# Results of two experts summed onto a base held in PSUM, in a block of time mixing and routed experts on one Trainium2 core

## The chip, the cores and the metric

The kernel runs on one core of one Trainium2 chip. The metric is the device time of one execution in microseconds (us), lower is better. Before the change three runs took 371.23, 371.76 and 371.91 us; the median is 371.76. One further execution was run under the hardware profiler. All rows below are of that one, and times "at" some us count from the start of its span.

## What is computed

`x` has 4 sequences of 1024 tokens with 128 channels, 4096 tokens in all. Two layers follow each other, each of them added to its input and normalised (mean and variance over the 128 channels, no gain or bias):

```python
x = layernorm(x + attention(x))          # a linear scan over time
x = layernorm(x + ffn(x))
# ffn, per token; two experts of eight are chosen
return x + shared_out + routed_out       # routed_out: two expert results, weighted
```

The final layer norm of `x + (x + shared_out + routed_out)` needs, for each token, one row that is known early (`base`, which holds `x` and half of the shared experts' sum, the common factor of two being taken out of the norm) and two rows that the routed experts deliver.

## The kernel before

**Tiling.** The tokens are cut into 8 chunks of 512 (`CHUNKS`), a chunk into 4 tiles of 128 tokens (`TILES`), with tokens on the partitions. `base` lies in SBUF as 128 partitions x 32 tiles x 128 channels in float32.

**Stages.** First a loop over the chunks does the time mixing, the first norm, the shared experts and the routing. It writes each token's row, twice, to a table in memory that is sorted by expert (GpSimd, L1382). Then 39 units of 256 sorted rows (`UNITS`) are run through their expert: transposes (L512), first layer (`unit_fc`, L527), a gelu on ScalarE (L684), a split into two half-precision parts on VectorE (L1268, L1270), second layer (`unit_proj`, L543), and a copy out of PSUM times the token's weight (`unit_y`, L692). GpSimd scatters a unit's result rows to memory, to the place of their token (`put_results`, L1414). Last comes the tail, and the change lies in it alone.

**The tail.** Every engine runs its own list of instructions in the order written. Semaphores connect the lists, there is no planner.
- SyncE (SP) waits for all scatters (L381), then issues eight loads of 512 KB, one per chunk, which bring a chunk's two result rows per token into SBUF as `yl[k]` (L383, semaphore `yl_in[k]`). `yl` takes the place of the routed weights, which are no longer needed. After that SP waits, chunk by chunk, until all four tiles are finished, and stores the chunk (L387).
- Chunk 0 is special: VectorE adds its two results onto `base` (`add_first`, L1326, L1328).
- For chunks 1 to 7 TensorE forms the sum of the two results with the identity matrix as weights, into one of four PSUM banks (`sum_results`, L603). A float32 matmul of 512 columns appears in the trace as two matmul instructions, so a chunk is four. Before the sums TensorE waits for the last gelu (L607).
- VectorE adds that sum to `base` in SBUF (`add_results`, L1300) and takes the statistics of the four tiles (`final_stats`, L1305).
- The chunks are normalised in three groups, `FINAL = ((0, 3), (3, 6), (6, 8))`. `final_norm` calls `moments` (L856 to L866) and `rsqrt` (L881 to L896), a chain of small operations of which each waits for the one before. `between` is a list of pieces of other work, one issued after each of the first links. The chain ends with `f_rstd` (L892) and `f_shift` (L895). So the adds and statistics of chunks 3 and 4 are issued inside group 0's chain, those of 6 and 7 inside group 1's.
- The finish, row x rstd + shift per tile, is shared between ScalarE (L773, the first `FIN_ACT[k]` tiles of a chunk) and VectorE (L1320, the others).

The PSUM banks were used by the units before: 0 to 3 by the first layer, 4 and 5 by the transposes, 6 and 7 by the second layer.

Of the kernel before, what the change touches and what calls it, by code (L numbers as in the profile page):

```python
# [6 lines left out]
ALU = mybir.AluOpType  # L7
ACT = mybir.ActivationFunctionType
# [7 lines left out]
B, T, C = 4, 1024, 128  # L16
TOKENS = B * T
CH = 512
TILES = CH // P
CHUNKS = TOKENS // CH  # L20
# [4 lines left out]
TOP_K = 2  # L25
# [4 lines left out]
UH = UT // P  # L30
# [3 lines left out]
UNITS = (TOP_K * TOKENS + E * (UT - 1)) // UT  # L34
# [7 lines left out]
YR = 4  # L42
HR = 2
BATCH = 2
MR = 16
FINAL = ((0, 3), (3, 6), (6, 8))
EXPERT_BITS = E.bit_length() - 1
# [21 lines left out]
LN = 2 * TILES * max(b - a for a, b in FINAL)  # L69


def build(nc, xT, w_att, vecs, w_sh, w_rt, cent, bias, kf, kh, kid, out):
    ctx = ExitStack()
    with ctx:
        def sb(name, shape, dt=F32):
            return ctx.enter_context(nc.sbuf_tensor(name, shape, dt))

        def sem(name):
            return ctx.enter_context(nc.semaphore(name))
# [8 lines left out]
        ident = consts[:, K_ID:K_ID + P]  # L88
# [36 lines left out]
        bst = sb("bst", [P, LN, 6])  # L125
        ln_m, ln_d, ln_s, ln_q, ln_e, var_e, root, rs_a, rs_b, rstd, shift = (
            sb(name, [P, LN]) for name in ("ln_m", "ln_d", "ln_s", "ln_q", "ln_e", "var_e", "root", "rs_a", "rs_b", "rstd", "shift"))
        f_rstd = [sb(f"f_rstd{i}", [P, LN]) for i in range(len(FINAL))]
        f_shift = [sb(f"f_shift{i}", [P, LN]) for i in range(len(FINAL))]
        x1 = [sb(f"x1_{i}", [P, TILES, C]) for i in range(2)]  # L130
        base = sb("base", [P, NT, C])
# [47 lines left out]
        xs_h = xs.rearrange("p r k c -> p (r k c)").bitcast(F16).rearrange("p (r k c) -> p r k c", k=UH, c=2 * ROW)  # L179
        second = sb("second", [P, MR, UH])  # L180
        unit_id = sb("unit_id", [P, MR, UH], I32)
        unit_z = sb("unit_z", [P, MR, UH])
        weight = sb("weight", [P, MR, UH])
        ys = [sb(f"ys{i}", [P, UH, C]) for i in range(YR)]
# [11 lines left out]
        yl = [late[:, k, :, :] for k in range(CHUNKS)]  # L196

        ps = ctx.enter_context(nc.psum_tensor("ps", [P, 8, 512], F32))
# [8 lines left out]
        FCU = [ps[:, i * 2:(i + 1) * 2, :].rearrange("p a n -> p (a n)") for i in range(2)]  # L207
        TRU = [ps[:, 4 + i, 0:UT].bitcast(F16).rearrange("p (s n) -> p s n", s=2) for i in range(2)]
        YU = [ps[:, 6 + i, 0:UH * C] for i in range(2)]
        SUM = [ps[:, i, :] for i in range(4)]  # L210


        consts_in = sem("consts_in")
# [70 lines left out]
        sums_ready = sem("sums_ready")  # L284
# [6 lines left out]
        u_xt = sem("u_xt")  # L291
# [5 lines left out]
        u_ys = [sem(f"u_ys{k}") for k in range(UH)]  # L297
        y_out = [sem(f"y_out{i}") for i in range(YR)]
        yl_in = [sem(f"yl_in{i}") for i in range(CHUNKS)]
        first_done = sem("first_done")  # L300
        total_done = sem("total_done")
        f_bst = sem("f_bst")
        f_mv = sem("f_mv")
# [3 lines left out]
        fin_dve = [sem(f"fin_dve{k}") for k in range(CHUNKS)]  # L307
# [9 lines left out]
        def _(sp):  # L317
# [43 lines left out]
            def load_unit(n):  # L361

                r = sp.value_load(unit_row[0:1, n:n + 1], min_val=0, max_val=DUMP)
                if n >= XR:
                    sp.wait_ge(u_turned, n - XR + 1)
                    sp.wait_ge(u_meta, (n - XR) // BATCH + 1)
                    sp.wait_ge(u_ids, (n - XR) // BATCH + 1)
                sp.dma_start(xs[:, n % XR, :, :], sorted_x[bass.ds(r, UT), :].rearrange("(k p) c -> p k c", p=P)).then_inc(xs_in[n % XR], 16)
# [15 lines left out]
            for k in range(CHUNKS):  # L384
                sp.wait_ge(fin_act[k], FIN_ACT[k])
                sp.wait_ge(fin_dve[k], TILES - FIN_ACT[k])
                sp.dma_start(out_v[k], base[:, k * TILES:(k + 1) * TILES, :]).then_inc(stored, 16)  # L387
# [4 lines left out]
        def _(pe):  # L392
# [88 lines left out]
            def last_step(q):  # L481

                route(q)
                shared_fc(q, 0)
                shared_fc(q, 1)
                pe.wait_ge(table_ready, 1)
                words = expert_words(0)
                first = words[0] & (E - 1)
                unit_turn(0)
                shared_proj(q, 0)  # L490
                shared_fc(q, 2)
                shared_proj(q, 1)
                shared_fc(q, 3)
                pe.wait_ge(w_low, E)
                unit_fc(0, first)
                for f in range(2, SF - 1):
                    shared_proj(q, f)
                    if f + 2 < SF:
                        shared_fc(q, f + 2)
                    if f == 4:  # L500
                        rank(q)
                unit_turn(1)
                shared_proj(q, SF - 1)
                return words, first
# [65 lines left out]
            words, first = last_step(LAST1)  # L570
# [9 lines left out]
            for n in range(UNITS + 2):  # L580
                g = int(n >= GU[0])
# [3 lines left out]
                if 0 < n < UNITS:  # L585
                    i = n - OFF[g]
# [7 lines left out]
                if n >= 2:  # L594
                    unit_proj(n - 2, e.pop(n - 2))

            def sum_results(k):

                pe.wait_ge(yl_in[k], 16)
                if k > 4:  # L600
                    pe.wait_ge(total_done, k - 3)
                for i in range(TOP_K):
                    mm = nc.tensor.matmul(SUM[k % 4].rearrange("p (t d) -> p t d", d=C), ident, yl[k][:, :, i * C:(i + 1) * C],  # L603
                                          start=(i == 0), stop=(i == TOP_K - 1))
                mm.then_inc(sums_ready, 1)

            pe.wait_ge(u_hid, UNITS * 2)  # L607
            for k in range(1, CHUNKS):
                sum_results(k)

# [2 lines left out]
        def _(act):  # L613
# [72 lines left out]
            def unit_y(n):  # L686
                act.wait_ge(u_y, n + 1)
                act.wait_ge(u_meta, n // BATCH + 1)
                if n >= YR:
                    act.wait_ge(y_out[n % YR], n // YR * 16 * UH)  # L690
                for k in range(UH):
                    ins = nc.scalar.activation(ys[n % YR][:, k, :], YU[n % 2][:, k * C:(k + 1) * C], ACT.Copy,  # L692
                                               scale=weight[:, n % MR, k:k + 1])
                    ins.then_inc(u_ys[k], 1)
# [72 lines left out]
            def finish(g, k):  # L767

                act.wait_ge(f_norm, g * 2 + 2)
                for t in range(FIN_ACT[k]):  # L770
                    j = (k - FINAL[g][0]) * TILES + t
                    row = base[:, k * TILES + t, :]
                    nc.scalar.activation(row, row, ACT.Identity, bias=f_shift[g][:, j:j + 1],  # L773
                                         scale=f_rstd[g][:, j:j + 1]).then_inc(fin_act[k], 1)

            for g in range(len(FINAL)):
# [5 lines left out]
        def _(dve):  # L782
            v = nc.vector
# [489 lines left out]
            def unit_meta(q):  # L1273

                units = range(q * BATCH, min((q + 1) * BATCH, UNITS))
                for n in units:
                    dve.wait_ge(xs_in[n % XR], (n // XR + 1) * 16)
                w = len(units)
                to = slice(units[0] % MR, units[0] % MR + w)
                token, first, share, step_ = (xs[:, units[0] % XR:units[0] % XR + w, :, C + i] for i in range(4))  # L1280
# [8 lines left out]
            for n in range(1, UNITS + 1):  # L1289
                if (n - 1) % BATCH == 0:  # L1290
                    unit_meta((n - 1) // BATCH)
                unit_split(n - 1)
                if n <= 12:
                    late(n - 1)

            def add_results(k):

                dve.wait_ge(sums_ready, k)
                rows_k = base[:, k * TILES:(k + 1) * TILES, :]
                v.tensor_tensor(rows_k, SUM[k % 4].rearrange("p (t d) -> p t d", d=C), rows_k, ALU.add).then_inc(total_done, 1)  # L1300

            def final_stats(g, k):
                dve.wait_ge(total_done, k + 1)
                for t in range(TILES):
                    v.bn_stats(bst[:, g % 2 * (LN // 2) + (k - FINAL[g][0]) * TILES + t, :], base[:, k * TILES + t, :]).then_inc(f_bst, 1)  # L1305

            def final_norm(g, between):
                w = (FINAL[g][1] - FINAL[g][0]) * TILES
                if g > 0:
                    dve.wait_ge(f_norm, g * 2)  # L1310
                moments(g, w, EPS / 4, f_bst, FINAL[g][1] * TILES, f_mv, g % 2 * (LN // 2))
                rsqrt(g, w, f_mv, f_rs, f_norm, f_rstd[g], f_shift[g], between)

            def finish(g, k):

                dve.wait_ge(f_norm, g * 2 + 2)
                for t in range(FIN_ACT[k], TILES):
                    j = (k - FINAL[g][0]) * TILES + t
                    row = base[:, k * TILES + t, :]
                    v.tensor_scalar(row, row, f_rstd[g][:, j:j + 1], f_shift[g][:, j:j + 1], ALU.mult, ALU.add).then_inc(fin_dve[k], 1)  # L1320

            def add_first():

# [5 lines left out]

            add_first()  # L1330
            final_stats(0, 0)
            for k in range(1, FINAL[0][1]):
                add_results(k)
                final_stats(0, k)
            final_norm(0, [lambda: add_results(3), lambda: final_stats(1, 3), lambda: add_results(4), lambda: final_stats(1, 4)])
            for k in range(FINAL[1][0] + 2, FINAL[1][1]):
                add_results(k)
                final_stats(1, k)
            final_norm(1, [lambda: add_results(6), lambda: final_stats(2, 6), lambda: add_results(7), lambda: final_stats(2, 7)])
            final_norm(2, [lambda: finish(1, 5)])  # L1340
            for k in range(*FINAL[2]):
                finish(2, k)


        @block.gpsimd
# [75 lines left out]


PREP_K, PREP_MIX, PREP_ALL = 7, 11, 18
FIN_ACT = [4, 4, 4, 4, 4, 3, 2, 1]


# ---- launch: one core; the host only lays data out
# [44 lines left out]
```

## Time and profile before

| | us |
|---|---|
| median of three runs | 371.76 |
| the profiled execution | 373.83 |
| its span, first to last instruction | 371.6 |
| VectorE busy in it | 300.0 |
| TensorE busy in it | 308.3 |
| ScalarE busy in it | 218.7 |

How to read it: the span is what the rows of the trace add up to; the 2.2 us by which the profiled execution is longer lie around it. Busy shares are averages over stages with different limits, so what a change in the tail can be worth is read from the tail: who waits for whom there, and at which of its two clock levels TensorE runs. A matmul's recorded duration includes the time in which the next one already runs, so a stream of them is timed from start to start.

### The profile page before, as it was taken

The numbers are of one execution on the slowest core, as the hardware profiler recorded it, in microseconds if no ns is written. First come the engines' busy times: TensorE is split into PE (matmuls) and PEld (weight loads), VectorE is DVE, ScalarE is ACT, GpSimd is POOL, SyncE is SP. The second block draws the span as 40 slices with busy tenths as digits, with TensorE's granted clock in tenths as the row PEclk, the third lists the DMA queues.
The fourth block names the chain that finished last, engine by engine and source line by source line (L and its number), as shares of the span: only waits on it lengthen the run. The fifth ranks groups of instructions, "written<-read, shape, count | busy, mean of one in ns | idle before, by whom it ended". The sixth has DMA issues, their size and how long they took to land.

```text
span 371.6 us, 9123 instructions
## 1 busy us (share of the span) xinstructions
PE 308.3 (83%) x2788; PEld 237.0 (64%) x2788; DVE 300.0 (81%) x960; ACT 218.7 (59%) x408; POOL 176.2 (47%) x197
## 2 busy tenths in 40 slices
PE   3656998999989989897886989999899999961950
PEld 1232683766737657376565779999799999950410
DVE  2899999999999998998894378998788788842594
ACT  1606558486485765857625557777677767740055
POOL 0020114562555625546176367777677777771000
PEclk9986999999999999998998999999999999995795
DMA  7302012030220402201004247325433321106824
GB/s 224 130 0 86 2 28 88 15 116 15 60 86 8 121 15 57 86 9 36 15 32 118 59 123 157 94 60 127 109 86 84 90 63 56 42 19 193 261 78 149
DMA packets 29545, 29.72 MB, mean 80 GB/s; under 512 B 4396, under 2 KB 25133, under 8 KB 29376
## 3 DMA queue, kind: packets, MB, share of 16 engines
q1 hardware_dynamic: 24960, 20.66, 20.7%
q0 software_dynamic: 4544, 8.54, 7.0%
q8 instruction: 23, 0.38, 0.4%
q14 instruction: 18, 0.15, 0.2%
HBM read 17.34 MB, written 12.75 MB: 81 GB/s over the span
## 4 chain that ended last, share of the span: by engine, by line
DVE 43%; PE 39%; issue 6%; POOL 4%; ACT 4%; DMA 3%; POOLq 1%; DVEq 0%; SPq 0%; ACTq 0%
PE ps L543 14%; PE ps L527 14%; DVE inverse L846 4%; DVE state L796 3%; DVE state L824 3%; DVE state L815 3%; PE ps L512 2%; POOL ap_ L1358 2%; PE ps L440 2%; DVE bst L901 2%; PE ps L603 2%; POOL num L1364 2%; PE ps L431 2%; DVE both L838 2%; DVE aq L828 1%
## 5 line engine op out<-in xcount | busy, mean ns | idle before, releaser
L1414 POOL DMA_INDIRECT routed_y<-ys,unit_id x78 | 81.6, 1046 | 28.1 <-issue 24.7
L440 PEld LDWEIGHTS ps<-sh_raw,hid 128*128 128x128 f32 x512 | 65.9, 194 | 14.6 <-ACT hid L670 6.0
L1382 POOL DMA_INDIRECT sorted_x<-rows,slot x64 | 63.4, 990 | 17.7 <-issue 15.3
L440 PE MATMUL ps<-sh_raw,hid 128*128 128x128 f32 x512 | 68.6, 280 | 3.4 <-ACT hid L670 3.4
L670 ACT ACTIVATE hid<-ps 128x512 f32<-128x512 f32 x64 | 37.5, 597 | 37.8 <-PE ps L431 37.7
L527 PE MATMUL ps<-ux,rt_w 128*128 128x256 f16 x468 | 57.5, 273 | 0.0
L543 PE MATMUL ps<-rt_w,hid_h 128*128 x624 | 56.9, 219 | 0.2
L1270 DVE SCALAR_TENSOR_TENSOR hid_l<-hid,hid_h 128x512 f16<-128x512 f32 x78 | 54.4, 698 | 2.7
L543 PE MATMUL ps<-rt_w,hid_l 128*128 x312 | 54.4, 219 | 0.0
L431 PE MATMUL ps<-x1t,sh_w 128*128 128x512 f16 x192 | 51.2, 382 | 0.0
L543 PEld LDWEIGHTS ps<-rt_w,hid_h 128*128 128x128 f16 x624 | 49.6, 98 | 1.6 <-issue 0.5
L527 PEld LDWEIGHTS ps<-ux,rt_w 128*128 x468 | 43.9, 98 | 5.1
L684 ACT ACTIVATE hid<-ps 128x512 f32<-128x512 f32 x78 | 44.5, 602 | 0.5 <-PE ps L527 0.2
L1268 DVE TENSOR_SCALAR hid_h<-hid 128x512 f16<-128x512 f32 x78 | 34.3, 440 | 12.9 <-ACT hid L684 11.8
L1358 POOL TENSOR_TENSOR ap_<-expd,state 128x512 f32<-128x512 f32 x8 | 8.7, 1086 | 72.8 <-DVE both L838 72.8
L692 ACT ACTIVATE ys<-ps,weight 128x128 f32<-128x128 f32 x78 | 24.4, 364 | 29.8 <-PE ps L543 29.8
L395 PE MATMUL ps<-xt,att_w 128*128 128x512 f32 x48 | 28.6, 679 | 12.6 <-DMA xt<-in_xT 9.7
L543 PEld LDWEIGHTS ps<-rt_w,hid_l 128*128 128x128 f16 x312 | 30.5, 98 | 0.0
L846 DVE RECIPROCAL inverse<-both 128x256 f32<-128x256 f32 x16 | 28.0, 1749 | 0.2
L396 PE MATMUL ps<-xt,att_w 128*128 128x512 f32 x48 | 26.7, 641 | 0.0
L773 ACT ACTIVATE base<-base,f_shift,f_rstd 128x128 f32<-128x128 f32 x26 | 10.2, 479 | 25.8 <-DVE f_shift L895 25.8
L676 ACT ACTIVATE ux<-ps 128x512 f16<-128x512 f16 x39 | 23.3, 597 | 2.4 <-PE ps L512 1.5
(163 smaller groups left out, 492.6 us busy)
## 6 DMA issues: line engine op xcount, KB each, us to landing
xs<-sorted_x SPq DMA_DIRECT2D x39, 132.0 KB, 2.5
stage<-in_w_rt SPq DMA_DIRECT2D x8, 512.0 KB, 3.5
rt_w<-routed_y SPq DMA_DIRECT2D x8, 512.0 KB, 7.4
xt<-in_xT SPq DMA_DIRECT2D x8, 256.5 KB, 3.3
out<-base SPq DMA_DIRECT2D x8, 256.0 KB, 2.3
routed_y<-ys,unit_id POOLq DMA_INDIRECT x78
sorted_x<-pad SPq DMA_DIRECT2D x9, 132.0 KB
sh_raw<-in_w_sh SPq DMA_DIRECT2D x1, 1024.0 KB, 6.3
```

The lines of the kernel that those rows point to most:

```text
L395: nc.tensor.matmul(bank, att_w[:, i, 0, :], xt[c.par][:, 1:CH + 1], start=True, stop=False)
L431: mm = nc.tensor.matmul(FCB[f % 2], sh_w[:, w, f * P:(f + 1) * P], x1t[c.par][:, s, :], start=(i == 0), stop=(i == 2))
L440: mm = nc.tensor.matmul(Y[:, t * C:(t + 1) * C], HID[f % 4][:, t * P:(t + 1) * P], sh_raw[:, 1, f * P:(f + 1) * P], start=(f == 0 and t == ...
L527: mm = nc.tensor.matmul(FCU[n % 2][:, f * UT:(f + 1) * UT], w, ux[n % 2][:, s, :], start=(f % 2 == 0 and i == 0), stop=(i == 2), skip_grou ...
L543: mm = nc.tensor.matmul(YU[n % 2][:, k * C:(k + 1) * C], h[s], w[a], start=(f == 0 and k == 0 and i == 0), stop=(f == FC - 1 and i == 2), ...
L670: nc.scalar.activation(HID[f % 4], FCB[f % 2], ACT.Gelu, scale=1.0 / (SW * SX)).then_inc(hid_done, 1)
L684: nc.scalar.activation(uhid[n % 2][:, part], FCU[n % 2][:, part], ACT.Gelu, scale=1.0 / (SW * SX)).then_inc(u_hid, 1)
L846: v.reciprocal(inverse[:, half], both[:, half]).then_inc(inverse_done, 1)
L1268: v.tensor_scalar(hid_h[n % HR][:, part], uhid[n % 2][:, part], SH, None, ALU.mult).then_inc(u_hidh, 1)
L1270: v.scalar_tensor_tensor(out=hid_l[n % HR][:, part], in0=uhid[n % 2][:, part], scalar=SH, in1=hid_h[n % HR][:, part], op0=ALU.mult, op1=AL ...
L1382: g_.indirect_dma_start(sorted_x, bass.IndirectOffsetOnAxis(ap=slot[c.par][:, k, t:t + 1].bitcast(U32), axis=0), rows[c.par][:, t, :], Non ...
L1414: g_.indirect_dma_start(routed_y, bass.IndirectOffsetOnAxis(ap=unit_id[:, n % MR, k:k + 1].bitcast(U32), axis=0), ys[n % YR][:, k, :], Non ...
```

## The change

The base of chunks 1 to 7 is written into PSUM by TensorE (identity times `base`, `base_first`), one bank per chunk, before the wait for the readback. The results are accumulated onto it with `start=False`. For chunks 2, 4 and 6 VectorE first adds the two results in SBUF (`add_pair`, semaphore `pair_done`), and TensorE accumulates one matmul instead of two. VectorE's add of sum and `base` is gone; statistics and finish of chunks 1 to 7 read PSUM. The lists of pieces that are issued inside the three chains change, and the finish is divided anew: chunks 5 and 7 by VectorE alone, all others by ScalarE alone.

```diff
...
+PAIRS = (2, 4, 6)
...
-        SUM = [ps[:, i, :] for i in range(4)]
+        SUM = [ps[:, k, :] for k in range(CHUNKS)]
...
+        pair_done = sem("pair_done")
...
+            def base_first(k):
+                nc.tensor.matmul(SUM[k].rearrange("p (t d) -> p t d", d=C), ident, base[:, k * TILES:(k + 1) * TILES, :],
+                                 start=True, stop=False, skip_group_check=True)
             def sum_results(k):
                 pe.wait_ge(yl_in[k], 16)
-                if k > 4:
-                    pe.wait_ge(total_done, k - 3)
-                for i in range(TOP_K):
-                    mm = nc.tensor.matmul(SUM[k % 4].rearrange("p (t d) -> p t d", d=C), ident, yl[k][:, :, i * C:(i + 1) * C],
-                                          start=(i == 0), stop=(i == TOP_K - 1))
+                if k in PAIRS:
+                    pe.wait_ge(pair_done, PAIRS.index(k) + 1)
+                for i in range(1 if k in PAIRS else TOP_K):
+                    mm = nc.tensor.matmul(SUM[k].rearrange("p (t d) -> p t d", d=C), ident, yl[k][:, :, i * C:(i + 1) * C],
+                                          start=False, stop=(i == TOP_K - 1 or k in PAIRS), skip_group_check=True)
                 mm.then_inc(sums_ready, 1)
             pe.wait_ge(u_hid, UNITS * 2)
+            pe.wait_ge(u_xt, UNITS)
+            for k in range(1, CHUNKS - 2):
+                base_first(k)
+            for i in (1, 0):
+                for k in range(UH):
+                    pe.wait_ge(u_ys[k], UNITS - i)
+                base_first(CHUNKS - 2 + i)
             for k in range(1, CHUNKS):
                 sum_results(k)
...
                 for t in range(FIN_ACT[k]):
-                    nc.scalar.activation(row, row, ACT.Identity, bias=f_shift[g][:, j:j + 1],
+                    nc.scalar.activation(row, row if k == 0 else SUM[k][:, t * C:(t + 1) * C], ACT.Identity, bias=f_shift[g][:, j:j + 1],
...
-            def add_results(k):
-
-                dve.wait_ge(sums_ready, k)
-                rows_k = base[:, k * TILES:(k + 1) * TILES, :]
-                v.tensor_tensor(rows_k, SUM[k % 4].rearrange("p (t d) -> p t d", d=C), rows_k, ALU.add).then_inc(total_done, 1)
+            def add_pair(k):
+                dve.wait_ge(yl_in[k], 16)
+                first, second_ = (yl[k][:, :, i * C:(i + 1) * C] for i in range(TOP_K))
+                v.tensor_tensor(first, first, second_, ALU.add).then_inc(pair_done, 1)
             def final_stats(g, k):
-                dve.wait_ge(total_done, k + 1)
+                if k == 0:
+                    dve.wait_ge(total_done, 1)
+                else:
+                    dve.wait_ge(sums_ready, k)
-                    v.bn_stats(bst[:, g % 2 * (LN // 2) + (k - FINAL[g][0]) * TILES + t, :], base[:, k * TILES + t, :]).then_inc(f_bst, 1)
+                    total = base[:, t, :] if k == 0 else SUM[k][:, t * C:(t + 1) * C]
+                    v.bn_stats(bst[:, g % 2 * (LN // 2) + (k - FINAL[g][0]) * TILES + t, :], total).then_inc(f_bst, 1)
...
-            def finish(g, k):
+            def finish(g, k, tiles=range(TILES)):
                 dve.wait_ge(f_norm, g * 2 + 2)
-                for t in range(FIN_ACT[k], TILES):
+                for t in tiles:
-                    v.tensor_scalar(row, row, f_rstd[g][:, j:j + 1], f_shift[g][:, j:j + 1], ALU.mult, ALU.add).then_inc(fin_dve[k], 1)
+                    v.tensor_scalar(row, row if k == 0 else SUM[k][:, t * C:(t + 1) * C], f_rstd[g][:, j:j + 1], f_shift[g][:, j:j + 1], ALU.mult, ALU.add).then_inc(fin_dve[k], 1)
             def add_first():
...
             add_first()
             final_stats(0, 0)
-            for k in range(1, FINAL[0][1]):
-                add_results(k)
-                final_stats(0, k)
-            final_norm(0, [lambda: add_results(3), lambda: final_stats(1, 3), lambda: add_results(4), lambda: final_stats(1, 4)])
-            for k in range(FINAL[1][0] + 2, FINAL[1][1]):
-                add_results(k)
-                final_stats(1, k)
-            final_norm(1, [lambda: add_results(6), lambda: final_stats(2, 6), lambda: add_results(7), lambda: final_stats(2, 7)])
-            final_norm(2, [lambda: finish(1, 5)])
-            for k in range(*FINAL[2]):
-                finish(2, k)
+            add_pair(2)
+            final_stats(0, 1)
+            final_stats(0, 2)
+            final_norm(0, [lambda: add_pair(4), lambda: final_stats(1, 3), lambda: final_stats(1, 4)])
+            add_pair(6)
+            final_stats(1, 5)
+            final_norm(1, [lambda: final_stats(2, 6)])
+            final_stats(2, 7)
+            final_norm(2, [lambda t=t: finish(1, 5, [t]) for t in range(TILES)])
+            finish(2, 7)
...
-FIN_ACT = [4, 4, 4, 4, 4, 3, 2, 1]
+FIN_ACT = [4, 4, 4, 4, 4, 0, 4, 0]
```

## Rows read from the trace of the kernel before

**Rows 1.** The head of the page.
```profile
span 371.6 us, 9123 instructions
```

**Rows 2.** Chain that ended last, from 331 us: start, us, what.
```profile
331.00 0.46 PE ps L543 x8
...
342.49 6.64 PE ps L603 x8
...
349.15 0.70 DVE base L1300
...
349.87 0.88 DVE bst L1305 x4
```

**Rows 3.** Busy time by windows: us, busy by engine (count), granted clock, DMA.
```profile
331.50:334.70 3.20, 0.00 (x0) 0.00 (x0) 0.00 (x0) 0.61 (x2) 2.29 (x4) 1.00 0.01 0
334.90:342.40 7.50, 0.00 (x0) 0.00 (x0) 1.47 (x3) 0.00 (x0) 0.76 (x1) 0.50 0.61 178
342.50:348.40 5.90, 5.90 (x7) 2.48 (x8) 2.25 (x9) 0.00 (x0) 0.00 (x0) 0.50 1.09 348
348.50:357.70 9.20, 9.19 (x22) 3.80 (x20) 8.11 (x39) 1.77 (x5) 0.00 (x0) 1.00 0.26 81
357.80:362.00 4.20, 0.00 (x0) 0.00 (x0) 4.05 (x21) 2.85 (x8) 0.00 (x0) 1.00 0.49 154
362.20:371.50 9.30, 0.00 (x0) 0.00 (x0) 4.20 (x24) 5.49 (x14) 0.00 (x0) 0.50 0.49 151
```

**Rows 4.** Line L603 (the sums): ns min/median/max, first and last start.
```profile
L603 PE MATMUL ps<-rt_w,consts x28: 592/592/1190, 342.5 to 357.1; 128*128 128x512 f32 x28
```

**Rows 5.** Line L383 (the readback), and its time to landing.
```profile
L383 SPq DMA_DIRECT2D rt_w<-routed_y x8: 371/552/1417, 336.9 to 342.5; - x8
...
DMA to landing us min/median/max: 3.9/7.4/8.9
```

**Rows 6.** Timeline of VectorE in the tail: start, us, engine, line.
```profile
346.27 0.69 DVE L1300 TENSOR_TENSOR base<-ps,base 128x512 f32<-128x512 f32 x1 [3.09 <-PE ps L603]
...
350.78 0.18 DVE L857 TENSOR_TENSOR ln_d<-bst 128x12 f32<-128x12 f32 x1
...
351.54 0.17 DVE L881 TENSOR_SCALAR root<-var_e 128x12 int32<-128x12 int32 x1
...
352.23 0.16 DVE L884 TENSOR_TENSOR rs_a<-root 128x12 f32<-128x12 f32 x1
...
353.13 0.15 DVE L885 SCALAR_TENSOR_TENSOR rs_b<-rs_a,var_e 128x12 f32<-128x12 f32 x1
...
354.71 0.15 DVE L888 TENSOR_TENSOR rs_a<-root 128x12 f32<-128x12 f32 x1
...
355.72 0.17 DVE L895 SCALAR_TENSOR_TENSOR f_shift<-ln_m,f_rstd 128x12 f32<-128x12 f32 x1
...
363.37 0.17 DVE L881 TENSOR_SCALAR root<-var_e 128x8 int32<-128x8 int32 x1
...
363.70 0.16 DVE L884 TENSOR_TENSOR rs_a<-root 128x8 f32<-128x8 f32 x1
...
365.31 0.17 DVE L895 SCALAR_TENSOR_TENSOR f_shift<-ln_m,f_rstd 128x8 f32<-128x8 f32 x1
```

**Rows 7.** Timeline of ScalarE: the finish, and a normalisation out of PSUM.
```profile
362.64 5.49 ACT L773 ACTIVATE base<-base,f_shift,f_rstd 128x128 f32<-128x128 f32 x14 [1.99 <-DVE f_shift L895]
...
196.22 1.51 ACT L649 ACTIVATE x<-ps,shift,rstd 128x128 f32<-128x128 f32 x4 [0.42 <-DVE shift L895]
```

**Rows 8.** VectorE's groups by form: busy us, mean ns.
```profile
L901 DVE BATCH_NORM_STATS2 bst<-ps 128x6 f32<-128x128 f32 x32 | 7.1, 283 | 0.0
L1305 DVE BATCH_NORM_STATS2 bst<-base 128x6 f32<-128x128 f32 x32 | 7.0, 280 | 0.1
...
L1241 DVE TENSOR_SCALAR w_row<-w_row,neg_w 128x512 f32<-128x512 f32 x1 | 0.5, 485 | 0.0
```

**Rows 9.** Line L387 (the stores): ns, first and last start.
```profile
L387 SPq DMA_DIRECT2D out<-base x8: 372/372/503, 357.6 to 368.2; - x8
```

## The prediction

> **What bounds the kernel now.** I read the page's head first: one execution spans 371.6 us [rows 1]. The next view is the chain of waits, cut to its end. It leaves the last expert matmul at 331.46, passes through a stretch in which no engine computes (results go to memory and are read back), enters TensorE at 342.49, and from 349.15 on it is VectorE, then ScalarE, to the end [rows 2]. So the changed lines are on the path from 342.49, and TensorE has 11.0 us with nothing to do just before.
>
> The windows show the clock. It is still 1.00 (2.4 GHz) up to 334.7, some 3.2 us after the last matmul, and 0.50 (1.2 GHz) from 334.9; the sums run at 0.50 for their first 5.9 us, without a pause, and at 1.00 from 348.5. After the last sum it stays 1.00 for another 4.2 us of idleness, to 362, and is then 0.50 again [rows 3]. One result of `ident` times 512 columns is two passes: seven start in 5.9 us at the low level (I reckon with 0.85 each), 22 in 9.2 us at the high one (0.43 each) [rows 3]. A sum of one chunk (four passes) is therefore 3.4 us or 1.7 us.
>
> The readback: eight loads, issued from 336.9 to 342.5. The first lands 3.9 us after its issue (340.8), the last 8.9 us (351.4), so one chunk every 1.5 us: chunk 1 at 342.35, 2 at 343.85, 4 at 346.9, 6 at 349.9 [rows 5].
>
> **The change, part by part.**
>
> *Seeds.* Seven matmuls of `ident` and `base`, 14 passes at 0.43, are 6.0 us: from 331.46 to 337.5, hidden by the 11.0 us [rows 2, 3]. They wait for ScalarE's last two result copies, which lie beside them, and what is queued behind them, chunk 1's sum, cannot start before 342.49 anyway. Even if all 14 ran at 0.85 they would end at 343.4, costing 0.9. SP's and POOL's queues get and lose nothing: 8 loads and 8 stores as before. Price: nothing.
>
> *Chunk 1 and the clock.* Between the seeds and 342.49 lie 5.0 us without a matmul. The clock fell after 3.2 us of that kind in one place and after a little over 4.2 in another [rows 3], so I take it to be low again when chunk 1 is summed, and to rise where it rose before, since chunks 1, 2 and 3 still run without a pause up to 349.8. Chunk 1's sum is ready at 346.25, as now [rows 6].
>
> *Chunk 2.* VectorE adds its two results in place, 0.7 us after 343.85, idle time today (it waits until 346.27 [rows 6]). TensorE then needs two passes where it needed four: ready at 346.25 + 1.7 = 347.95, not 349.13. VectorE's add of `base` (0.70, from 349.15 [rows 2]) is gone too, so the statistics of chunk 2 start at 348.0 and not at 349.87. **Minus 1.9.**
>
> *First normalisation.* Statistics 0.9 (349.87 to 350.78 [rows 2, 6]), moments 0.76 (350.78 to 351.54), so the root link comes at 349.65. A link of the chain costs 0.2 alone, 0.69 with an add behind it, 0.90 with statistics [rows 6]. Before, two adds and two statistics lay there: 3.17 from the root link to L888 (351.54 to 354.71). Now it is the add of chunk 4 (0.69), statistics of 3 (0.90) and of 4 (0.8), and a plain link: 2.6. But a wait is new: chunk 4's matmul is released by that add, at 350.43, and takes 0.1 to start, 0.43 to its second pass and 0.6 [rows 4] to its result, 351.55, while VectorE is ready at 351.25. So 0.3 of waiting; chunks 5 to 7 are queued behind it on TensorE, and none is late by it. L888 comes at 352.55, `f_shift` 1.0 later at 353.55 (355.72 before). **Minus 0.3.**
>
> *Second normalisation.* From one `f_shift` to the next VectorE took 6.7 us (355.72 to 362.44, which is 0.2 before ScalarE's start [rows 7]). Now: add of 6 0.7, statistics of 5 0.98 (0.88 [rows 2] and 0.1 to the next operation), moments 0.76, root link with statistics of 6 0.90, three links 0.6, five more 1.0: 4.95, `f_shift` at 358.5. Chunk 6's matmul (released at 354.35, ready 355.4) and chunk 7's (four passes, ready 357.1) are in time. **Minus 1.8.**
>
> *Third normalisation.* It took 2.9 (362.44 to 365.3 [rows 6, 7]). Statistics of chunk 7 now stand ahead of it (0.98), then moments 0.76, four links with one finished tile of chunk 5 each at 0.33 (363.37 to 363.70 [rows 6]), 1.0 to the end: 4.05, at 362.55. **Plus 1.2.**
>
> *Tail.* ScalarE's 14 tiles from 362.64 ended the kernel's work, with the last store at 368.2 [rows 7, 9]. Now it has 8 tiles from 358.7 (0.39 each, done 361.8, before it is needed) and then chunk 6's four from PSUM, which took 1.51 elsewhere [rows 7]: 362.75 to 364.3; the stores of 6 and 7 leave at 364.4 and 364.9. VectorE's four tiles of chunk 7 end at 363.9, beside that. 2.35 us from `f_shift` to the last store instead of 2.9. **Minus 0.6.** The 3.4 us behind the last store stay [rows 1, 9].
>
> *Reading PSUM.* Statistics cost 283 ns from PSUM and 280 from SBUF [rows 8]: nothing. VectorE's two-scalar finish is not seen with PSUM. Lower bound: as from SBUF. Upper: 512 columns with one SBUF input take 485 ns [rows 8], an operation that also reads PSUM 690 [rows 6], 0.05 per 128 columns, 0.2 for the four on the path. I take nothing, as the nearest row, the statistics, shows nothing.
> The Trainium skill (VectorE: DVE Perf Modes, "Why PSUM operands drop a tier") says that a float32 `tensor_scalar` goes at double rate from SBUF only; by an estimate from that page it is 0.067 us per tile, and the sum would come out 0.27 smaller. No row here shows it.
>
> **Sum:** -1.9 - 0.3 - 1.8 + 1.2 - 0.6 = -3.4 us. The profiled execution took 373.83 us (span 371.6 and 2.2 around it), 0.6% above the median of 371.76; 370.4 profiled is **368.4 us** as median.
>
> **Rivals.**
> *The seeds keep the clock up.* If it is at 1.00 at 342.49, chunk 1's sum is ready at 344.4, chunk 2's (released at 344.6) at 345.7, 2.25 us before my time, and later steps move along, since chunk 4 has landed at 346.9 and chunk 6 before 351.4: -5.7, 366.1 us. For it: the seeds shorten the pause from 11.0 to 5.0. Against it: both pauses shown ended the upper level in less [rows 3]. 0.10.
> *The clock never rises.* TensorE now pauses for the adds of 4 and 6; should it stay at 1.2 GHz, 22 passes at 0.85 fill 342.49 to 361.4 and chunk 7's sum, not VectorE, ends last: statistics at 361.6, `f_shift` 365.6, last store 367.95, a gain of 0.3: 371.5, no change. Against it: it rose at 348.4 after an unbroken stretch that is still there. 0.08.
> *Slower: the seeds push the readback.* The scatter of the last results and the loads run while TensorE reads `base` in SBUF. Every us by which the loads land later moves the whole chain. From 3.4 us on the gain is gone; if all 6.0 us of the seeds count, 374.4 us. For it: the two overlap in time, which they never did in this stage. Against it: nothing in the chain connects the two, and TensorE is busy beside the same kind of scatter in all units before. 0.06.
>
> **How the numbers follow.** My forecast has 0.76, with a range of its own of 367.3 to 369.6: the clock may rise some 1.5 us earlier in an execution (which helps the kernel before more, by 0.3), the finish may cost 0.2, each hand-over between VectorE and TensorE may be 0.1 longer, and a late add of 4 or 6 may add half a us. Taking in the first rival, the range is 366.0 to 369.6 and leaves out 0.14 and the edges. A measurement of this kernel can tell about 0.2% (0.74 us) from no change: faster 0.86 (forecast and first rival), same 0.08, slower 0.06.
>
> **What would show it.** Seeds as 14 passes from about 331.5 to 337.5; clock 0.50 at 342.5 and 1.00 from about 348.4; statistics of chunk 2 at 348.0 from the span's start; a short wait of VectorE for TensorE in the first chain of links; three `f_shift`s near 353.5, 358.5 and 362.5; ScalarE last. Wrong if chunk 1 is summed at 1.00, if sums after 348.5 run at 0.85 a pass, if loads land later than 340.8 to 351.4, or if links with a finished tile exceed 0.33.

## The result, and the profile after

The changed kernel takes **370.17 us** in the median of 17 runs (368.48 to 373.38), the kernel before 372.39 in 17 runs beside them: ratio 0.993, interval 0.9907 to 0.9954. It is faster, as forecast, but the time lies above the range of 366.0 to 369.6. Two later timings of the same file (six runs each) gave ratios of 0.9899 and 0.9907; of all 29 runs the median is 369.97, of the 45 runs of the kernel before beside them 372.55. So the change is worth about 2.6 us, with 2.2 to 3.4 in the three timings by themselves, where I had written 3.4.

The profiled execution took 368.48 us. The page's head:
```profile
span 366.2 us, 9139 instructions
```
Against [rows 1] that is 5.4 us less, twice what the medians show. What of it is not the change comes out below. First the steps, in the timeline of TensorE (start, us, engine, line). The seeds are the matmuls that write `base` into PSUM; a pass is one of the two matmul instructions of a result:
```profile
329.92 6.23 PE L601 MATMUL ps<-base,consts 128*128 128x512 f32 x14
341.13 5.10 PE L610 MATMUL ps<-rt_w,consts 128*128 128x512 f32 x8 [4.98 <-DMA rt_w<-routed_y]
```
The seeds are there, 14 passes in 6.2 us, inside the wait for the readback. The first sum starts 11.04 us after the last expert matmul (330.09 to 341.13); it was 11.05 (331.44 to 342.49). The windows show the clock (columns as in [rows 3]):
```profile
336.20:340.50 4.30, 0.00 (x0) 0.00 (x0) 0.87 (x2) 0.00 (x0) 0.00 (x0) 1.00 0.79 265
341.20:343.90 2.70, 2.70 (x4) 1.15 (x5) 1.41 (x5) 0.00 (x0) 0.00 (x0) 0.50 1.09 348
344.00:357.60 13.60, 8.72 (x20) 3.18 (x18) 11.71 (x64) 5.68 (x16) 0.00 (x0) 1.00 0.61 193
```
The level fell between 340.5 and 341.2, in the pause between seeds and first sum, and chunk 1 is summed at 0.50, as I had taken it. But here it rose 2.9 us after the first sum had started, in [rows 3] 5.95 after it. VectorE's timeline holds the three chains:
```profile
344.56 1.75 DVE L1323 BATCH_NORM_STATS2 bst<-ps 128x6 f32<-128x128 f32 x8 [1.25 <-PE ps L610]
...
349.15 0.89 DVE L1323 BATCH_NORM_STATS2 bst<-ps 128x6 f32<-128x128 f32 x4 [0.33 <-PE ps L610]
...
351.18 0.17 DVE L909 SCALAR_TENSOR_TENSOR f_shift<-ln_m,f_rstd 128x12 f32<-128x12 f32 x1
...
356.13 0.17 DVE L909 SCALAR_TENSOR_TENSOR f_shift<-ln_m,f_rstd 128x12 f32<-128x12 f32 x1
...
357.29 0.17 DVE L872 TENSOR_TENSOR ln_s<-bst 128x8 f32<-128x8 f32 x1
357.63 0.17 DVE L873 TENSOR_TENSOR ln_m<-bst 128x8 f32<-128x8 f32 x1 [0.17 <-issue]
...
358.20 0.17 DVE L895 TENSOR_SCALAR root<-var_e 128x8 int32<-128x8 int32 x1
358.28 0.41 DVE L1338 TENSOR_SCALAR base<-ps,f_rstd,f_shift 128x128 f32<-128x128 f32 x1
358.60 0.16 DVE L898 TENSOR_TENSOR rs_a<-root 128x8 f32<-128x8 f32 x1
358.67 0.41 DVE L1338 TENSOR_SCALAR base<-ps,f_rstd,f_shift 128x128 f32<-128x128 f32 x1
359.00 0.16 DVE L899 SCALAR_TENSOR_TENSOR rs_b<-rs_a,var_e 128x8 f32<-128x8 f32 x1
...
359.79 0.15 DVE L902 TENSOR_TENSOR rs_a<-root 128x8 f32<-128x8 f32 x1
...
360.78 0.17 DVE L909 SCALAR_TENSOR_TENSOR f_shift<-ln_m,f_rstd 128x8 f32<-128x8 f32 x1
```
A chain here is the row of small operations that ends in one group's `f_shift`, and a link is one of them. Chunk 4's statistics wait 0.33 us for TensorE (0.3 forecast). From `f_shift` to `f_shift` the second chain takes 4.95 us, as forecast. The third takes 4.65, where 4.05 was forecast. Two things are to be seen in it. A link with a finished tile is 0.40 us long (358.20, 358.60, 359.00, ... 359.79), since the tile, now read from PSUM, takes 0.41; in [rows 6] such a link was 0.33. And `ln_m` starts 0.34 after `ln_s`, not 0.09, after 0.17 us in which VectorE waited for nothing that the profile shows. ScalarE ends the work, as forecast:
```profile
361.05 1.50 ACT L787 ACTIVATE base<-ps,f_shift,f_rstd 128x128 f32<-128x128 f32 x4 [1.82 <-DVE f_shift L909]
```

**A measure that compares traces.** One execution may reach the last stage 2 us earlier than another (330.09 to 332.32 below). I therefore take the "tail": from the end of the last expert matmul to the end of the span. All times in us; the second and third chain are counted from `f_shift` to `f_shift`:

| trace | last expert matmul | clock at first sum, rise after it | 1st `f_shift` after first sum | 2nd | 3rd | tail |
|---|---|---|---|---|---|---|
| before | 331.44 | 0.50, 5.95 | 13.23 | 6.72 | 2.87 | 40.1 |
| before again (e4) | 331.64 | 0.50, 5.61 | 13.06 | 6.71 | 2.87 | 39.9 |
| after | 330.09 | 0.50, 2.86 | 10.05 | 4.95 | 4.65 | 36.1 |
| after again (e3) | 330.33 | 0.50, 6.18 | 11.28 | 4.94 | 4.65 | 37.4 |
| after, third (e10) | 330.96 | 0.50, 5.97 | 11.28 | 4.95 | 4.66 | 37.3 |
| e1, after kept busy | 332.32 | 1.00 | 9.22 | 4.94 | 4.65 | 35.1 |
| e2, before kept busy | 330.42 | 1.00 | 10.31 | 6.72 | 2.87 | 37.2 |
| e5, no pairs | 330.90 | 0.50, 5.34 | 12.03 | 4.35 | 4.40 | 37.5 |
| e6, pairs on GpSimd | 330.77 | 1.00 | 10.40 | 4.35 | 4.56 | 35.8 |
| e7, no finish in chain | 331.74 | 1.00 | 10.38 | 4.35 | 3.80 | 35.3 |
| e8, one pair, kept busy | 331.29 | 1.00 | 8.51 | 4.36 | 3.80 | 33.7 |
| e9, one pair | 330.63 | 0.50, 4.67 | 10.23 | 4.37 | 3.80 | 35.1 |

### The profile page after: what moved, and what is told of

It reads as the page before. It is cut to its first block, busy times and chain, and to the rows that moved or that the text cites. A ratio compares the mean times of both kernels' runs of the same rounds, so it can differ in the third digit from the quotient of the medians.

```text
span 366.2 us, 9139 instructions
## 1 busy us (share of the span) xinstructions
PE 308.9 (84%) x2796; PEld 237.1 (65%) x2796; DVE 298.9 (82%) x958; ACT 217.1 (59%) x406; POOL 176.9 (48%) x197
## 4 chain that ended last, share of the span: by engine, by line
DVE 43%; PE 38%; issue 6%; POOL 4%; ACT 4%; DMA 3%; POOLq 1%; DVEq 0%; SPq 0%; ACTq 0%
PE ps L545 14%; PE ps L529 14%; DVE inverse L860 4%; DVE state L810 3%; DVE state L838 3%; DVE state L829 3%; PE ps L514 3%; POOL ap_ L1375 2%; PE ps L442 2%; DVE bst L915 2%; ACT x L663 2%; PE ps L433 2%; POOL num L1381 2%; DVE both L852 2%; DVE aq L842 1%
## 5 line engine op out<-in xcount | busy, mean ns | idle before, releaser
L1399 POOL DMA_INDIRECT sorted_x<-rows,slot x64 | 64.4, 1006 | 17.7 <-issue 15.4
L684 ACT ACTIVATE hid<-ps 128x512 f32<-128x512 f32 x64 | 37.4, 596 | 37.8 <-PE ps L433 37.7
L397 PE MATMUL ps<-xt,att_w 128*128 128x512 f32 x48 | 27.3, 652 | 13.1 <-DMA xt<-in_xT 9.9
L398 PE MATMUL ps<-xt,att_w 128*128 128x512 f32 x48 | 25.7, 618 | 0.0
L433 PEld LDWEIGHTS ps<-x1t,sh_w 128*128 128x128 f16 x192 | 17.8, 98 | 10.1 <-issue 0.4
```

The costliest lines, as they stand in the source:

```text
L397: nc.tensor.matmul(bank, att_w[:, i, 0, :], xt[c.par][:, 1:CH + 1], start=True, stop=False)
L433: mm = nc.tensor.matmul(FCB[f % 2], sh_w[:, w, f * P:(f + 1) * P], x1t[c.par][:, s, :], start=(i == 0), stop=(i == 2))
L684: nc.scalar.activation(HID[f % 4], FCB[f % 2], ACT.Gelu, scale=1.0 / (SW * SX)).then_inc(hid_done, 1)
L1399: g_.indirect_dma_start(sorted_x, bass.IndirectOffsetOnAxis(ap=slot[c.par][:, k, t:t + 1].bitcast(U32), axis=0), rows[c.par][:, t, :], Non ...
```

## The experiments

The theory is that the steps hold within some tenths of a us and that the clock at the first sums makes the spread; the rivals are that the change costs something ahead of the tail, and that it brings less inside it than the profiled execution shows. The ten kernels stand in three groups (e1 to e4, e5 to e7, e8 to e10), each beside its own runs of the kernel before. The profile of each is one execution, the median comes from six runs (e4: twelve).

**e3, e10, e4: the same files again.** No edit.

> The changed kernel once more, for another execution under the profiler. Theory 1: the clock falls before chunk 1 is summed and rises at another time than 2.9 us after the first sum; the tail is 35.8 to 37.0 us, longer the later it rises; the time is 2.2 to 2.9 us below the kernel before. Theory 2: the stretch up to the last expert matmul is about 1 us longer than in a profile of the kernel before.

> The changed kernel a third time, for its time on a third set of runs and its clock in a third profile. Theory 1: 2.2 to 3.4 us (0.6 to 0.9%) below the kernel before; tail between 36.0 and 37.4 us, in order of how late the clock rises; third chain 4.65 us and second 4.95 whatever the clock does.

> The kernel before once more, for another execution under the profiler. Theory 1: the clock rises earlier than 5.95 us after the first sum, and the tail is shorter than the 40.1 us of the first profile, 38.4 at the least. Theory 2: the tail is 40.1 us again. Both: time equal to the kernel before within the interval.

Measured: e3 369.1 us, ratio 0.9899 (0.9881 to 0.9917); e10 370.14, 0.9907 (0.987 to 0.9944); e4 373.08, 1.0009 (0.9981 to 1.0037). The windows of e3:
```profile
341.40:347.50 6.10, 6.09 (x7) 2.52 (x8) 2.95 (x12) 0.00 (x0) 0.00 (x0) 0.50 1.09 348
347.70:361.00 13.30, 6.95 (x16) 2.37 (x14) 11.88 (x69) 7.32 (x20) 0.00 (x0) 1.00 0.41 127
```
and its timeline of VectorE:
```profile
346.93 0.89 DVE L1323 BATCH_NORM_STATS2 bst<-ps 128x6 f32<-128x128 f32 x4 [0.82 <-PE ps L610]
...
350.67 0.89 DVE L1323 BATCH_NORM_STATS2 bst<-ps 128x6 f32<-128x128 f32 x4 [0.33 <-PE ps L610]
...
352.69 0.17 DVE L909 SCALAR_TENSOR_TENSOR f_shift<-ln_m,f_rstd 128x12 f32<-128x12 f32 x1
...
357.63 0.17 DVE L909 SCALAR_TENSOR_TENSOR f_shift<-ln_m,f_rstd 128x12 f32<-128x12 f32 x1
...
362.28 0.17 DVE L909 SCALAR_TENSOR_TENSOR f_shift<-ln_m,f_rstd 128x8 f32<-128x8 f32 x1
```
Here the clock rose 6.18 us after the first sum (341.41), as in the kernel before, and this is the trace to hold against the forecast: statistics of chunk 2 5.52 us after the first sum (5.51 forecast), first `f_shift` 11.28 after it (11.06 forecast). With a late rise the tail is 37.3 and 37.4 instead of 39.9 and 40.1: minus 2.5 to 2.8 us. The first profile's 36.1 is the early rise, worth 1.2. And another 1.35 of its 5.4 us lie ahead of the tail: the last expert matmul ends between 330.1 and 332.3, and kernels with and without seeds lie mixed in that (330.09 to 332.32, 330.42 to 331.64). So no cost or gain of the change shows there, though a spread of 2 us could hide a small one; that the tail's 2.5 to 2.8 agree with the 2.6 of the medians speaks against it. For e3 I had expected less: a tail of 35.8 to 37.0 and 2.2 to 2.9 us below the kernel before, where 37.4 and 3.4 came out. The idea behind that, that the clock mostly rises earlier than in [rows 3], fell: of five executions of the two files it did so clearly in one.

**e1 and e2: TensorE busy until the readback lands.** After the seeds, five more results into a bank that nobody reads:
```diff
+            for n in range(5):
+                nc.tensor.matmul(SUM[0].rearrange("p (t d) -> p t d", d=C), ident, base[:, TILES:2 * TILES, :],
+                                 start=True, stop=True, skip_group_check=True)
             for k in range(1, CHUNKS):
                 sum_results(k)
```


> The changed kernel with five more matmuls of ident and base behind the seeds, into the unused bank 0, so that TensorE is busy up to about 0.6 us before chunk 1's results land; the output is the same. Theory 1 (the clock: the forecast took the time at which the clock rises from one execution in which it rose late, 5.95 us after the first sum; elsewhere it rises earlier, and that helps the kernel before more): with the clock at 1.00 throughout, from the last expert matmul to the end of the span it is 34.9 us, and the time is 4.4 us (1.2%) below the kernel before and about 1.7 below the changed one. Theory 2 (the change itself costs about a microsecond in the stages ahead of the tail): the stretch up to the last expert matmul is about 1 us longer than in the kernel before, and the gain over the kernel before is 3.3 us or less.

The same in the kernel before, without anything else of the change:
```diff
             pe.wait_ge(u_hid, UNITS * 2)
+            pe.wait_ge(u_xt, UNITS)
+            for n in range(12):
+                nc.tensor.matmul(ps[:, 4, :].rearrange("p (t d) -> p t d", d=C), ident, base[:, TILES:2 * TILES, :],
+                                 start=True, stop=True, skip_group_check=True)
```


> The kernel before with twelve such matmuls in the wait for the readback (bank 4) and nothing else of the change; the output is the same. Theory 1: clock 1.00 at chunk 1; last expert matmul to end of span 37.1 us where the profile of the kernel before shows 40.1 and I expect 38.4 to 40.1 over executions; 2.2 us (0.6%) below the kernel before, so that the clock alone is worth what the whole change was measured to be worth. Theory 2: the same gain here, as the change is not in it; but then the distance from this kernel to the changed one kept busy is about 1.2 us and not 2.2.

Measured: e1 367.79 us, 0.9868 (0.9849 to 0.9887); e2 369.74, 0.9929 (0.9908 to 0.995). Windows of e2, before and behind its first sum:
```profile
330.50:341.00 10.50, 10.28 (x24) 4.19 (x23) 1.05 (x2) 0.59 (x2) 3.24 (x4) 1.00 0.39 113
341.50:356.00 14.50, 12.23 (x28) 5.17 (x28) 12.61 (x60) 4.05 (x11) 0.00 (x0) 1.00 0.68 215
```
and of e1, behind it:
```profile
343.20:357.00 13.80, 10.39 (x22) 3.82 (x22) 11.61 (x61) 4.41 (x12) 0.00 (x0) 1.00 0.75 238
```
With no pause the clock stays at 1.00 through the sums. In the kernel before this alone takes 2.8 us off the tail (40.0 to 37.2), as much as the whole change does with the clock low; on top of the change it takes 2.2 (37.3 to 35.1), 2.06 of it in the first chain (11.28 to 9.22). At the high level the change is worth 2.1 (37.2 to 35.1), and 2.0 in the medians. The clock and the change's own gain add up almost fully: 4.9 together, where 2.8 and 2.5 to 2.8 would be 5.3 to 5.6. So the change did not live from the clock.

**e5: without the pairs.** All results are summed by TensorE; `PAIRS` is empty and the three `add_pair` are gone:
```diff
-PAIRS = (2, 4, 6)
+PAIRS = ()
...
-            add_pair(2)
...
-            final_norm(0, [lambda: add_pair(4), lambda: final_stats(1, 3), lambda: final_stats(1, 4)])
-            add_pair(6)
+            final_norm(0, [lambda: final_stats(1, 3), lambda: final_stats(1, 4)])
```


> The changed kernel without the adds of pairs: TensorE accumulates two matmuls for every chunk, VectorE's three adds are gone; the output is the same. Theory 1 (each step is worth what the re-timed chain says): with the clock low at chunk 1 and rising late, chunk 2 is ready 1.2 us later, the first chain waits for chunk 4's sum at the high clock (f_shift 12.3 us after the first sum starts, 11.3 with pairs), and the second chain is 0.7 shorter for the missing add: the tail is about 0.4 us longer than with pairs, 0.1 or less if the clock rises early. Against the kernel before 2.3 to 3.4 us less. Rival (the pairs are what gains, by taking the load off TensorE at the low clock): the tail is 1.2 us longer or more, and the time 1.5 us or less below the kernel before.

Measured: 370.51 us, 0.9927 (0.9899 to 0.9955); tail 37.5 against 37.3 and 37.4. The first chain is 0.75 longer without the pairs (12.03 for 11.28), the second 0.6 shorter (4.35 for 4.95): what the pairs take off TensorE they put on VectorE. The clock was not equal, though. In e5 it rose 5.34 us after the first sum, in e3 6.18, and VectorE waits for TensorE up to chunk 4 in e5. A pass takes 0.85 us at the low level and 0.43 at the high one, so with e3's rise e5 would, by an estimate from these figures, be 0.4 us longer. The third part of the change is then worth some 0.5 us, near the 0.4 expected; the medians (2.65 below the kernel before, 2.2 to 3.4 with the pairs) cannot show it. The gap ahead of `ln_m` is not in this trace, and the third chain is 4.40; VectorE's timeline shows what the tiles cost by themselves:
```profile
360.36 0.17 DVE L895 TENSOR_SCALAR root<-var_e 128x8 int32<-128x8 int32 x1
360.44 0.40 DVE L1338 TENSOR_SCALAR base<-ps,f_rstd,f_shift 128x128 f32<-128x128 f32 x1
360.77 0.15 DVE L898 TENSOR_TENSOR rs_a<-root 128x8 f32<-128x8 f32 x1
...
361.95 0.16 DVE L902 TENSOR_TENSOR rs_a<-root 128x8 f32<-128x8 f32 x1
```
Four links in 1.59 us (360.36 to 361.95), where four times 0.33 are 1.32.

**e6: e1 with the pairs 4 and 6 on GpSimd**, which is idle then; the statistics of chunk 4 move four links back:
```diff
-            final_norm(0, [lambda: add_pair(4), lambda: final_stats(1, 3), lambda: final_stats(1, 4)])
-            add_pair(6)
+            final_norm(0, [lambda: final_stats(1, 3), lambda: None, lambda: None, lambda: None, lambda: final_stats(1, 4)])
...
+            for k in PAIRS[1:]:
+                pool.wait_ge(yl_in[k], 16)
+                first, second_ = (yl[k][:, :, i * C:(i + 1) * C] for i in range(TOP_K))
+                g_.tensor_tensor(first, first, second_, ALU.add).then_inc(pool_done, 1)
```


> As e1, with the pairs of chunks 4 and 6 added by GpSimd, which is idle in the tail, and the statistics of chunk 4 issued four links later; the output is the same. Theory 1 (VectorE's chain is the bound from chunk 2 on, so its work counts in full): the wait for chunk 4 (0.3) and both adds (0.7 each, half hidden in the first) leave it; first f_shift 8.5 us after the first sum starts (9.2 in e1), second 4.2 after that (4.95), tail 33.7 us against 35.07; time 6.0 us (1.6%) below the kernel before. Rival (the readback or TensorE is the bound): VectorE waits for chunk 4 or 5 instead, and the tail is within 0.4 us of e1. The issue gap of 0.17 us before ln_m in the third chain: if it belongs to a place in VectorE's list of instructions, it moves to another instruction, as the list is shorter.

Measured: 368.18 us, 0.9871 (0.9844 to 0.9898), tail 35.8: my expectation fell (33.7), and its rival too (within 0.4 of e1's 35.1). The second chain lost the 0.6 us of the add, but the first grew by 1.2 (10.40 for 9.22). The timeline of all engines shows why:
```profile
346.36 1.26 POOL L1443 TENSOR_TENSOR rt_w<-rt_w 128x512 f32<-128x512 f32 x1 [11.36 <-DMA rt_w<-routed_y]
346.39 1.26 DVE L877 TENSOR_TENSOR ln_m<-bst 128x12 f32<-128x12 f32 x1
...
349.38 1.26 POOL L1443 TENSOR_TENSOR rt_w<-rt_w 128x512 f32<-128x512 f32 x1 [1.77 <-DMA rt_w<-routed_y]
349.54 1.13 DVE L906 TENSOR_TENSOR rs_a<-root 128x12 f32<-128x12 f32 x1
```
Operations on 12 columns that take 0.17 us elsewhere take 1.26 and 1.13, to the very end of GpSimd's add. The Trainium skill (SBUF — State Buffer, "Who interferes with whom") says that a VectorE instruction with two inputs in SBUF contends with a GpSimd instruction that reads SBUF, and that the one that comes second stands still. The trace agrees: both started within 0.16 us behind GpSimd's add, and ended 0.03 us after it. Without GpSimd's adds the first chain is 8.51 (e8, below).

**e7: e6 without tiles in the third chain**; ScalarE finishes chunk 5:
```diff
-            final_norm(2, [lambda t=t: finish(1, 5, [t]) for t in range(TILES)])
+            final_norm(2, [])
...
-FIN_ACT = [4, 4, 4, 4, 4, 0, 4, 0]
+FIN_ACT = [4, 4, 4, 4, 4, 4, 4, 0]
```


> As e6, with chunk 5 finished by ScalarE, so that no finished tile stands between the links of the third chain; the output is the same. Theory 1: links without a tile are 0.2 and not 0.4, so the third f_shift comes 3.85 us after the second and not 4.65 (3.6 if the issue gap is elsewhere); ScalarE then works through chunks 3, 4, 5 and 6 without a pause, 16 tiles of 0.36, and ends 0.35 us earlier than in e6. Rival (the finish from PSUM costs nothing, and the 4.65 us have another cause): the third chain stays above 4.3 us.

Measured: 368.68 us, 0.9888 (0.9858 to 0.9919), tail 35.3. The third chain, in VectorE's timeline:
```profile
358.83 0.16 DVE L879 TENSOR_TENSOR ln_q<-ln_d 128x8 f32<-128x8 f32 x1
359.07 0.17 DVE L881 TENSOR_SCALAR ln_e<-ln_s 128x8 f32<-128x8 f32 x1
...
359.48 0.17 DVE L899 TENSOR_SCALAR root<-var_e 128x8 int32<-128x8 int32 x1
359.69 0.17 DVE L902 TENSOR_TENSOR rs_a<-root 128x8 f32<-128x8 f32 x1
359.89 0.17 DVE L903 SCALAR_TENSOR_TENSOR rs_b<-rs_a,var_e 128x8 f32<-128x8 f32 x1
```
Links of 0.2 us, and 3.80 from `f_shift` to `f_shift` instead of 4.56 (3.85 expected): the four tiles had cost 0.76. In the median that can't be seen beside e6: it is 0.5 us higher, and the intervals overlap.

**e8 and e9: one pair, nothing on GpSimd**, with and without the five extra results. The edit is that of e7 on the changed kernel, with `PAIRS = (2,)`, the adds of 4 and 6 left out of VectorE's list and the statistics of chunk 4 four links back:
```diff
-PAIRS = (2, 4, 6)
+PAIRS = (2,)
...
-            final_norm(0, [lambda: add_pair(4), lambda: final_stats(1, 3), lambda: final_stats(1, 4)])
-            add_pair(6)
+            final_norm(0, [lambda: final_stats(1, 3), lambda: None, lambda: None, lambda: None, lambda: final_stats(1, 4)])
```


> As e1 (TensorE kept busy through the wait), but with one pair only, chunk 2, added by VectorE in time that it has; chunks 4 and 6 are four matmul instructions each; statistics of chunk 4 issued four links later; chunk 5 finished by ScalarE. The output is the same. Theory (VectorE's chain is the bound at the high clock, and in e6 it was held up by GpSimd's adds): first f_shift 8.4 us after the first sum starts (9.2 in e1, 10.4 in e6), second 4.35 later, third 3.8 later; tail 33.2 us against 35.1 in e1; 6.3 us (1.7%) below the kernel before. Rival (TensorE, with 26 passes of 0.43 instead of 22, becomes the bound): VectorE waits for chunk 4, 5 or 7 for more than 0.5 us in all, and the tail is above 34.5 us.

> As e8 without the matmuls that keep TensorE busy, so that the clock is low when chunk 1 is summed. The output is the same. Theory: chunk 2 as late as in the changed kernel (5.5 us after the first sum starts if the clock rises late), the later chains as in e8 with up to 0.5 us of waiting for chunks 4 and 5; tail 36.3 us if it rises late, 35 if early; 3.7 us (1.0%) below the kernel before, so that the clock is worth 2.6 us of e8's gain. Rival as in e8: above 37 us.

Measured: e8 367.65 us, 0.985 (0.9809 to 0.9891), tail 33.7; e9 368.31, 0.9867 (0.983 to 0.9903), tail 35.1. ScalarE in e8:
```profile
351.25 1.65 ACT L790 ACTIVATE base<-base,f_shift,f_rstd 128x128 f32<-128x128 f32 x4 [19.30 <-DVE f_shift L912]
352.81 8.52 ACT L790 ACTIVATE base<-ps,f_shift,f_rstd 128x128 f32<-128x128 f32 x24
```
e8 beats both kernels, by 5.7 us against the one before (6.3 expected) and by 2.5 against the changed one beside it (e10). At the same clock it is 1.4 better in the tail than e1 (33.7 to 35.1). ScalarE now runs from the first `f_shift` to the end without a pause and ends last, at 361.33; that is 0.5 above what I expected of the tail, and the next bound. e9's clock rose 4.67 us after its first sum, earlier than e3's, so how its 2.3 us against e3 divide between edit and clock stays open; the 1.4 of e8 and e1 don't depend on that. For e9 I had expected 3.7 us below the kernel before, with 2.6 of e8's gain due to the clock; it is 5.0 below. Between e9 and e8 the tail differs by 1.4 us and the median by 0.7, with intervals that overlap, so what the five extra results still bring in this kernel is not shown by the timings.

## Why the prediction missed

The mechanism was right, and so were the signs of all five terms. The step that failed is **"Third normalisation"**: plus 1.2 was written, and it is plus 1.8 (4.65 for 2.87). What the prediction had named as a sign of being wrong is there: a link with a finished tile exceeds 0.33; it is 0.40. Step by step, against e3, whose clock rose as in [rows 3]:

| step | forecast, us | e3 |
|---|---|---|
| first sum to statistics of chunk 2 | 5.51 | 5.52 |
| first sum to first `f_shift` | 11.06 | 11.28 |
| to the second | 4.95 | 4.94 |
| to the third | 4.05 | 4.65 |
| to the last store | 2.35 | 2.26 |
| in all | 22.41 | 23.13 |

*Chunk 2, second normalisation, tail, seeds, chunk 1:* within 0.1 us. *First normalisation:* 0.2 longer than written, so minus 0.1 and not minus 0.3, most of it in hand-overs around chunk 4 (statistics of chunk 4 2.05 us after the root link, 1.90 forecast). *Third normalisation:* 0.27 of the 0.6 are the four tiles from PSUM, 0.41 us each and not 0.34. I had put this at nothing, after the statistics, which cost the same from both memories [rows 8]; an operation with two scalars and one input is not of their kind. My upper bound of 0.2 for the four was too low as well. By the Trainium skill (VectorE: DVE Perf Modes, "Why PSUM operands drop a tier") a float32 operation that reads PSUM loses the double rate, and the estimate from it beside my sum was 0.27 for the four. The trace agrees with it. Another 0.25 is the gap ahead of `ln_m`, which no row of before shows. It stands there in all four traces whose VectorE list is that of the change (after, e1, e3, e10). In e6 to e9, with two adds fewer ahead of it, it stands two operations further, ahead of `ln_e` (358.83 to 359.07 in e7, where 0.08 is usual); in e5, with three fewer, it would stand ahead of `var_e`, which waits 0.2 us for `ln_e` anyway, and nothing is seen. That fits a fixed place in VectorE's list of instructions; the cause itself was not tested. The last 0.09 is the start of the statistics behind `f_shift`, which I had not counted.

That makes minus 2.6 instead of minus 3.4: the steps are 0.7 us longer in all, and the five terms, added before rounding, make 3.3 (25.71 us before, 22.41 forecast). The pooled timings have 2.6 as well. By themselves they could not tell the two apart: the three go from 2.2 to 3.4.

The other part of the miss is the level from which I counted: 371.76 was the median of three runs, 372.39 that of the 17 beside the result. 372.39 less 2.6 is 369.8, just above the range's end of 369.6. Each half alone would have stayed inside (369.2 and 369.0): the range's upper side was too narrow for a reference of three runs.

*The rivals.* The seeds did not keep the clock up: it is still 1.00 at 340.5 and 0.50 at 341.2, in a pause of 5.0 us. Where e1 keeps it up, the gain is 4.7 us in the medians and 4.9 in the tail (40.0 to 35.1), where the rival had 5.7. The clock rose in every profiled execution. The readback was not pushed: the first sum comes 11.0 to 11.1 us after the last expert matmul in all five traces of the two files.

## What to carry to other kernels

Before a stage is shortened, read at which clock it runs: here a dozen results computed for nobody during a DMA wait brought as much as the rewritten sums (2.8 us of tail), and both together nearly the sum of the two. An operation that moves from one engine to another is worth what the receiving engine has to spare on the path; the pairs took 0.75 us out of the first chain, where VectorE waits for TensorE, and put 0.6 into the second, and what is left is too small for these timings to show. A price for an operation should come from a row of the same operation, and a reference from more than three runs when the effect is under 1%.

## What was not expected of the hardware

- GpSimd's add of 512 columns (1.26 us) holds up VectorE's smallest operations for its whole length: 1.26 and 1.13 us instead of 0.17.
- The clock's rise after the first sum came at 2.86, 4.67, 5.34, 5.61, 5.95, 5.97 and 6.18 us in seven executions with pauses of 4.9 to 11.0 us ahead; between executions of the changed kernel that moves the tail by 1.2 us. What sets it was not tested.
- VectorE pauses for 0.17 us at one place of its list, with nothing awaited that the profile shows, in all four traces of the same list; with two instructions fewer ahead of it the pause stood two instructions further, in four traces. Its cause was not tested.
